# Row sums read one part later, DMA adds in every block, and x1 added by DMA, in a graph attention aggregation

### What does this kernel compute?

```python
mask = (adj > 0).astype(x.dtype)
for h in range(8):
    feats = x_normed @ kernels[h]
    diff = (feats @ attn_self[h])[:, None] - (feats @ attn_neigh[h])[None, :]
    dense = jnp.exp(-(diff * diff)) * mask
    dense = dense / (dense.sum(axis=1, keepdims=True) + EPS)
    outs.append(dense @ feats + biases[h])
x = x + relu(concatenate(outs, axis=-1))
```

### What does the change do?

The adds of `partial` by DMA and of `dve_partial` by VectorE run over all blocks of a part. `partial` is doubled by the parity of the part, and the totals are read in a `flush` after the third step of the next part (`FLUSH_AT = 2`); no sums are taken in a part's first three steps, and at most two turns in a step after that. ScalarE copies the sums out after the flush. A chunk's four mask tiles stay for both parts of the chunk. `x1` is added into `y` by an accumulating DMA, and VectorE only rectifies. `w` has seven slots, and the turning back comes every five steps.

```diff
-MASK_SLOTS = 2
+MASK_SLOTS = 4
-    WS = 8
+    WS = 7
-    TURN_AT, TURN_EVERY = 4, 6
+    TURN_AT, TURN_EVERY = 4, 5
-    DMA_ENDS = BLOCKS - 4
-    DVE_ENDS = BLOCKS - 2
+    FLUSH_AT = 2
...
-        partial = sb("partial", [P, CHAINS, 2, MC])
+        partial = sb("partial", [P, 2, CHAINS, 2, MC])
-        x1 = sb("x1", [P, MT, GH * F])
...
         def on_tensor(k):
-            return [a for a in range(GH) if not (k < DMA_ENDS and a in DMA_HEADS)
-                    and not (k < DVE_ENDS and k % 2 and a == DVE_HEAD)]
+            return [a for a in range(GH) if a not in DMA_HEADS and not (k % 2 and a == DVE_HEAD)]
         def sums_of_part():
...
-                while len(waiting) >= 2:
+                while k > FLUSH_AT and len(waiting) >= 2 and len(turns[k]) < 2:
                     turns[k].append(waiting[:2])
                     waiting = waiting[2:]
-            waiting += [(BLOCKS, DVE_HEAD)]
-            waiting += [(BLOCKS + 1 + i, a) for i in range(CHAINS) for a in DMA_HEADS]
-            while waiting:
-                turns[-1].append(waiting[:2])
-                waiting = waiting[2:]
...
         @block.sync
-            for i in range(MASK_SLOTS, STEPS // MASK_BLOCKS):
-                chunk, _, k = at(MASK_BLOCKS * i)
-                sp.wait_ge(masked, PAIRS * MASK_BLOCKS * (i - MASK_SLOTS + 1))
-                sp.dma_start(mask_tile[:, i % MASK_SLOTS, :, :], mask_dram[chunk, :, k:k + MASK_BLOCKS, :]
-                             ).then_inc(mask_loaded[i % MASK_SLOTS], 16)
+            for chunk in range(1, N // MC):
+                for i in range(MASK_SLOTS):
+                    used = (GROUPS * chunk - 1) * BLOCKS + (i + 1) * MASK_BLOCKS
+                    sp.wait_ge(masked, PAIRS * used)
+                    sp.dma_start(mask_tile[:, i, :, :], mask_dram[chunk, :, i * MASK_BLOCKS:(i + 1) * MASK_BLOCKS, :]
+                                 ).then_inc(mask_loaded[i], 16)
...
         @block.gpsimd
...
                 if k < CHAINS:
-                    if q:
-                        pool.wait_ge(w_used, BLOCKS * q)
-                    pool.dma_start(partial[:, chain, :, :], w[:, g % WS, DMA_HEADS[0]:GH, :]
-                                   ).then_inc(dma_added[chain], 16)
+                    if q >= 2:
+                        pool.wait_ge(flushed, q - 1)
+                    pool.dma_start(partial[:, q % 2, chain, :, :], w[:, g % WS, DMA_HEADS[0]:GH, :]
+                                   ).then_inc(dma_added[q % 2][chain], 16)
                     return
...
+            def add_x1(q):
+                chunk, group, _ = at(q * BLOCKS)
+                pool.wait_ge(y_ready, q + 1)
+                pool.dma_start(y[:, :, :], x1_view[chunk, group], accum_op=ALU.add).then_inc(x1_added, 16)
+            def store(q):
+                chunk, group, _ = at(q * BLOCKS)
+                pool.wait_ge(x1_added, 16 * (q + 1))
+                pool.dma_start(y_view[chunk, group], y[:, :, :]).then_inc(y_stored, 16)
             for q in range(PARTS):
-                for k in range(ADD_AT + 3 if q else DMA_ENDS):
-                    if k < DMA_ENDS:
-                        add(q * BLOCKS + k)
-                if q:
-                    pool.wait_ge(y_ready, q)
-                    chunk, group, _ = at((q - 1) * BLOCKS)
-                    pool.dma_start(y_view[chunk, group], y[:, :, :]).then_inc(y_stored, 16)
-                chunk, group, _ = at(q * BLOCKS)
-                pool.dma_start(x1[:, :, :], x1_view[chunk, group]).then_inc(x1_loaded, 16)
+                for k in range(BLOCKS):
+                    add(q * BLOCKS + k)
+                    if q and k == ADD_AT + 2:
+                        add_x1(q - 1)
+                    if q and k == ADD_AT + 5:
+                        store(q - 1)
+            add_x1(PARTS - 1)
+            store(PARTS - 1)
...
         @block.scalar
...
                     act.wait_ge(w_used, g - WS + 1 + LINGER)
-                    if (g - WS) % BLOCKS < DMA_ENDS:
-                        chain = (g - WS) % BLOCKS % CHAINS
-                        act.wait_ge(dma_added[chain], dma_adds(g - WS, chain))
+                    of, chain = (g - WS) // BLOCKS % 2, (g - WS) % BLOCKS % CHAINS
+                    act.wait_ge(dma_added[of][chain], dma_adds(g - WS, chain))
                     act.wait_ge(dve_added, dve_adds(g - WS))
...
+            def copy_sums(q):
+                act.wait_ge(flushed, q + 1)
                 act.activation(sumsT[:, :], psR[:, 0:HALF], ACT.Copy).then_inc(outT_copied, 1)
...
+                if behind == FLUSH_AT and q >= 1:
+                    copy_sums(q - 1)
...
         @block.vector
...
-            def add_x1(q):
-                dve.wait_ge(x1_loaded, 16 * (q + 1))
+            def rectify(q):
                 dve.wait_ge(biased, q + 1)
-                dve.scalar_tensor_tensor(out=y[:, :, :], in0=y[:, :, :], scalar=0.0, in1=x1[:, :, :],
-                                         op0=ALU.max, op1=ALU.add).then_inc(y_ready, 1)
+                dve.tensor_scalar(y[:, :, :], y[:, :, :], 0.0, None, ALU.max).then_inc(y_ready, 1)
...
         @block.tensor
...
+            def flush(q):
+                last = q * BLOCKS + BLOCKS - 1
+                for chain in range(CHAINS):
+                    pe.wait_ge(dma_added[q % 2][chain], dma_adds(last, chain))
+                    for u, a in enumerate(DMA_HEADS):
+                        half_sums(u, a, partial[:, q % 2, chain, a - DMA_HEADS[0], :], stop=(chain == CHAINS - 1 and u == 1))
+                pe.wait_ge(dve_added, dve_adds(last))
+                half_sums(0, DVE_HEAD, dve_partial[:, :], stop=True).then_inc(flushed, 1)
...
                 gather(g)
+                if q >= 0 and k == FLUSH_AT:
+                    flush(q)
+            flush(PARTS - 1)
```

More of the change, by code:

```diff
@@ L1077, in aggregate @@
         back_ready = sem("back_ready")
-        dve_added = sem("dve_added")
-        dma_added = [sem(f"dma_added{i}") for i in range(CHAINS)]
+        dve_added, flushed = sem("dve_added"), sem("flushed")
+        dma_added = [[sem(f"dma_added{parity}{i}") for i in range(CHAINS)] for parity in range(2)]
         nat_ready, eps_added, recip_ready, divided = sem("nat_ready"), sem("eps_added"), sem("recip_ready"), sem("divided")
-        biased, x1_loaded, y_ready, y_stored = sem("biased"), sem("x1_loaded"), sem("y_ready"), sem("y_stored")
+        biased, y_ready, x1_added, y_stored = sem("biased"), sem("y_ready"), sem("x1_added"), sem("y_stored")
         block = stack.enter_context(nc.Block())
@@ L1094, in dma_adds @@
             q, k = divmod(g, BLOCKS)
-            in_part = (DMA_ENDS - chain + CHAINS - 1) // CHAINS
-            return 16 * (in_part * q + (min(k, DMA_ENDS - 1) - chain + CHAINS) // CHAINS)
+            in_part = (BLOCKS - chain + CHAINS - 1) // CHAINS
+            return 16 * (in_part * (q // 2) + (k - chain + CHAINS) // CHAINS)
         def dve_adds(g):
             q, k = divmod(g, BLOCKS)
-            taken = min((k + 1) // 2, DVE_ENDS // 2)
-            return (DVE_ENDS // 2 - 1) * q + (max(taken - 1, 1) if taken else 0)
+            taken = (k + 1) // 2
+            return (BLOCKS // 2 - 1) * q + (max(taken - 1, 1) if taken else 0)
         def on_tensor(k):
-            return [a for a in range(GH) if not (k < DMA_ENDS and a in DMA_HEADS)
-                    and not (k < DVE_ENDS and k % 2 and a == DVE_HEAD)]
+            return [a for a in range(GH) if a not in DMA_HEADS and not (k % 2 and a == DVE_HEAD)]
         def sums_of_part():
@@ L1114, in sums_of_part @@
                 turns.append([])
-                while len(waiting) >= 2:
+                while k > FLUSH_AT and len(waiting) >= 2 and len(turns[k]) < 2:
                     turns[k].append(waiting[:2])
                     waiting = waiting[2:]
-            waiting += [(BLOCKS, DVE_HEAD)]
-            waiting += [(BLOCKS + 1 + i, a) for i in range(CHAINS) for a in DMA_HEADS]
-            while waiting:
-                turns[-1].append(waiting[:2])
-                waiting = waiting[2:]
+            assert not waiting
             assert all(k - unit[0] <= LINGER for k in range(BLOCKS - 1) for two in turns[k] for unit in two)
@@ L1153, in add @@
                     return
-                pool.wait_ge(dma_added[chain], dma_adds(g, chain) - 16)
-                pool.dma_start(partial[:, chain, :, :], w[:, g % WS, DMA_HEADS[0]:GH, :], accum_op=ALU.add
-                               ).then_inc(dma_added[chain], 16)
-            for q in range(PARTS):
-                for k in range(ADD_AT + 3 if q else DMA_ENDS):
-                    if k < DMA_ENDS:
-                        add(q * BLOCKS + k)
-                if q:
-                    pool.wait_ge(y_ready, q)
-                    chunk, group, _ = at((q - 1) * BLOCKS)
-                    pool.dma_start(y_view[chunk, group], y[:, :, :]).then_inc(y_stored, 16)
-                chunk, group, _ = at(q * BLOCKS)
```

(45 more changed lines are left out.)

### Where does the old version spend its time?

The page is one execution under the profiler, slowest core; times in us unless marked ns, Lnnn a source line. Parts: engine busy times, 40 slices in busy tenths (PEclk is TensorE's granted clock), DMA queues, the critical chain, the costliest instruction groups (busy, mean ns, idle before and its releaser), DMA issues. The chain is left out here.

```text
span 3282.1 us, 48076 instructions
## 1 busy us (share of the span) xinstructions
PE 3109.0 (95%) x17964; PEld 1179.7 (36%) x17964; DVE 2051.9 (63%) x2853; ACT 1427.3 (43%) x979; POOL 1063.9 (32%) x1046
## 2 busy tenths in 40 slices
PE   6886999999999999999897999999999999999998
PEld 2332444444444444444343222222222222222222
DVE  5553333333333333333246999999999999999997
ACT  2231111111111111111144777667676667667674
POOL 1114344444444444444342222222222222222222
PEclk8997999999999999999898999999999999999999
DMA  5887677667666776667421999888889899888887
GB/s 167 193 175 197 167 184 183 182 184 183 181 181 181 184 183 182 182 183 183 120 68 55 187 199 203 192 194 191 195 191 200 187 204 203 191 195 192 194 193 150
DMA packets 494413, 587.09 MB, mean 179 GB/s; under 512 B 362864, under 2 KB 362864, under 8 KB 494256
## 3 DMA queue, kind: packets, MB, share of 16 engines
q0 software_dynamic: 101456, 361.03, 48.5%
q1 hardware_dynamic: 392800, 223.94, 27.7%
HBM read 223.08 MB, written 41.94 MB: 81 GB/s over the span
## 5 line engine op out<-in xcount | busy, mean ns | idle before, releaser
L1214 DVE SCALAR_TENSOR_TENSOR w_w<-mask_tile,w_w 128x1024 f32<-128x1024 int8 x1024 | 1191.9, 1218 | 48.9 <-ACT w_w L1186 48.2
L1186 ACT ACTIVATE w_w<-w_psD,neg_unit 128x2048 f32<-128x2048 f32 x512 | 1007.6, 1968 | 416.8 <-PE w_psD L1296 415.9
L1310 PE MATMUL w_psO<-w_w,feats 128*64 128x512 f32 x4096 | 993.5, 606 | 0.0
L611 PE MATMUL a_psS<-hT_hi,a_gT 128*128 128x512 f16 x2048 | 619.7, 381 | 30.5 <-DMA a_gT<-g_dram 16.3
L1155 POOL DMA_DIRECT2D w_partial<-w_w x400 | 342.4, 856 | 794.4 <-DVE w_w L1214 737.8
L644 ACT ACTIVATE a_scores<-a_scores,a_neg_max 128x4096 f32<-128x4096 f32 x32 | 118.7, 3710 | 829.2 <-DVE a_neg_max L680 829.2
L674 DVE CUSTOM_DVE_ANT_0 a_scores<-a_psS,a_adj,a_row_scale 128x512 f32<-128x512 f32 x256 | 192.2, 751 | 398.0 <-PE a_psS L611 329.0
L575 POOL TENSOR_SCALAR a_flags<-a_strip 128x1024 int8<-128x1024 f32 x128 | 357.2, 2791 | 184.0 <-DMA a_strip<-adjT 181.1
L685 DVE SCALAR_TENSOR_TENSOR a_p_lo<-a_scores,a_p_hi 128x1024 f16<-128x1024 f32 x128 | 157.1, 1249 | 378.4 <-ACT a_p_hi L650 378.4
L1310 PEld LDWEIGHTS w_psO<-w_w,feats 128*64 128x64 f32 x4096 | 248.6, 136 | 397.5 <-issue 323.2
L611 PE MATMUL a_psS<-hT_lo,a_gT 128*128 128x512 f16 x1024 | 389.9, 381 | 0.0
(11 more groups left out here) (177 smaller groups left out, 2074.8 us busy)
## 6 DMA issues: line engine op xcount, KB each, us to landing
w_partial<-w_w POOLq DMA_DIRECT2D x448, 512.0 KB, 6.5
a_adj<-adj SPq DMA_DIRECT2D x128, 512.0 KB, 4.7
a_strip<-adjT POOLq DMA_DIRECT2D x128, 512.0 KB, 5.5
mask_tile<-mask_dram SPq DMA_DIRECT2D x64, 512.0 KB, 6.6
mask_dram<-a_flags POOLq DMA_DIRECT2D x128, 128.0 KB, 3.1
q_xh<-x SPq DMA_DIRECT2D x32, 256.0 KB, 3.3
q_xs<-x SPq DMA_DIRECT2D x32, 256.0 KB, 3.1
g_dram<-q_wq POOLq DMA_DIRECT2D x32, 256.0 KB, 3.1
```

What stands on the lines that cost most here:

```text
L611: mm = pe.matmul(psS[c % 2][:, :], gT[:, b.parity, g, t * P:(t + 1) * P], res[hT][:, t, c * TPC:(c + 1) * TPC, :], start=(i == 0), stop=(i ...
L1186: act.activation(w[:, slot, :, :], psD[:, :].rearrange("p (a m) -> p a m", a=GH), ACT.Exp, scale=res["neg_unit"][:, :]).then_inc(exped, 1)
L1214: dve.scalar_tensor_tensor(out=w[:, slot, heads, :], in0=mask_tile[:, i % MASK_SLOTS, g % MASK_BLOCKS, :].unsqueeze(1).broadcast_to([P, 2, ...
L1310: mm = pe.matmul(psO[pair][F * i:F * i + F, :], feats[:, k, F * head:F * head + F], w[:, slot, 2 * pair + i, :], start=(k == 0), stop=(k = ...
```

### How fast was the old version?

| | before |
|---|---|
| median of 3 runs (lowest to highest) | 3284.89 us (3278.14 to 3367.36) |
| the profiled execution's own time | 3283.7 us |
| span of its trace | 3282.1 us |
| TensorE busy | 3109.0 us (95%) |
| VectorE busy | 2051.9 us (63%) |
| ScalarE busy | 1427.3 us (43%) |
| GpSimd busy | 1063.9 us (32%) |
| mean granted TensorE clock | 0.982 |
| DMA | 587.09 MB, mean 179 GB/s |

### What did the forecast say?

TensorE was taken to set the aggregation's pace, with DMA transfers setting part of it: an estimated 91.4 us a part gains 10 us, the end costs 8; likeliest 3284 us, range 3262 to 3345.

### Did it help?

The edit hardly moved the run time (-0.28%).

The changed kernel took 3274.05 us (median of nine runs, 3269.35 to 3277.18), the kernel before 3283.74 us beside it. The ratio is 0.9972, with a 95% interval of 0.9962 to 0.9983: 0.3% faster, some 10 us. It leaves out one slow execution of the kernel before, of 3367.36 us.

A forecast was written before the change was run, and what follows sets the result against it.

The forecast's parts named there:

- TensorE's account: Aggregation: fewer turns of sums and a turn-back in an idle step win TensorE about 1.5 us a part, 24 in all.
- The flush, counted as four turns: Aggregation, next part's step that reads the totals: four turns of sums, a step of about 4.06 us.
- Turning back every five steps: Aggregation: one turn-back a part now falls into an idle step and hides some 0.2 us.
- the transfers were to take back 0.9 us a part: Aggregation: DMA queue's 34 transfers and two masks need 90.1 us; estimated part 91.4 us, against 90.5 from TensorE alone.
- The end: Last part: the flush's wait (about 1.5 us) and x1 added by DMA (6.5 us) cost 8 us.
- The x1 add: Kernel's end: adding x1 by DMA ahead of the store puts another 6.5 us in line.
- The flush's wait: Last part: its last add lands 6.5 us after issue and the flush waits for it, about 1.5 us.
- The rival named: Aggregation: full queues stretch chains, exponential waits for slots; 96 us a part, kernel 3357 us; slower by over 2%: 0.14.

### Why was the prediction partly right?

The measured 3274 us lie in the forecast range, and faster by under 2% was within what was called likeliest; but the gain was 10 us where 1 was forecast (2 by the terms of its sum), and that total hid two misses of opposite sign. The main cause of the outcome: TensorE sets the pace of the aggregation, and the change takes 1.6 us of its work and idle time out of each of the sixteen parts (91.96 to 90.34 us), 24.5 us from the aggregation's first distances to the last block's sums; the end of the kernel, where nothing is left to hide a DMA, gives 14.7 us back. About 10 us had been forecast for the first and 8 for the second, so that the total came so near is in part luck.

- **TensorE's account held.** The prediction counted a part's turns of row sums (two units each, a unit one head of one block) and its steps without any, and got 1.5 us a part, 24 us in all. Measured were 1.6 and 24.5, and TensorE's matmuls had no wait for VectorE, the other engine that was busy nearly throughout. The flush, counted as four turns, holds three and a half; its step took 4.05 us where 4.06 was forecast. The split was a little off: the sums bring 1.23 us (with the sums put back as before and all else changed, a part took 91.57 us, against 90.34), where 1.3 was forecast. Turning back every five steps brings 0.37 (mean parts of 91.96 and 91.59 us) where 0.2 was forecast: in a full step a turn-back adds 0.49 us, but it makes a step that would idle only 0.13 longer, 2.68 us instead of 2.55. That one number alone, put into the kernel before, made the kernel 3278.3 us, against 3282.8 beside it.

- **The step that failed: the transfers were to take back 0.9 us a part** ("an estimated 91.4 us a part"). They took 0.1: the mean part is 90.44 us. With every add cut to half its columns, the part stayed at 90.34 us, though the rate fell from 210 to 117 GB/s. The prediction had priced a transfer at 2.56 us by sharing out the queue's packet time, and got a demand of 90.1 us a part. But packet time isn't capacity: its share stood at 1.03 after the change, and at 1.05 with the masks loaded for every part, where the engines moved 219 GB/s. The Trainium skill, in Perfetto Trace Analysis under "Identifying the Most-Contended Engine", warns that occupancy misleads for DMA, as there are 16 engines; the trace agrees, with a share of 1.03 in a stretch that TensorE paces. What the prediction feared is close, though: two mask loads more per part, priced at 3 us, did lengthen it by 1.05, mostly in TensorE's waits for late adds (12.4 us between 1895 and 3220 us, against 0.6), and the kernel to 3289.6 us. So keeping the masks for both parts of a chunk, which gains nothing by itself, is what lets the four further adds a part stay hidden.

- **The end was mis-sized**, 8 us forecast against 14.7. The x1 add was forecast at 6.5 us, and the gap between rectification and store grew by 6.0 (0.3 to 6.3); VectorE's shorter instruction gave 0.5 back (1.23 to 0.69 us). With the last part's x1 loaded early and added by VectorE the end lost 5.5 us and the kernel took 3266.2 us. The flush's wait was forecast at 1.5 us, but the stretch from the last block's sums to the copy of the sums grew by 7.0. TensorE waited 5.3 us of it for the last two adds (3.84 and 1.44), and its matmuls ran slower there, as told below. The forecast has no term for a queue that is behind when the part ends: GpSimd waited 2.22 and 1.60 us for earlier adds to land and issued the last one only at 3238.0, 1.3 us ahead of the last block's sums, and TensorE's wait for it ended at 3246.3, some 8 us after its issue. With the last part's adds ended four blocks early, the 7.0 us went, and the kernel took 3269.9 us. The last 0.9 us lie between the issue of the last store and the end, and their cause stays open.

- **The clock was not in the sum.** With TensorE's waits of 3.84 and 1.44 us in the last flush, its granted clock fell to 0.65 in that stretch and to 0.50 (1.2 GHz) in the next. Behind the second wait 16 matmuls of the sums took 1.93 us, where 1.07 is their time at the full clock, and each round of turning back took 1.84 us instead of 1.48: 1.4 us more in four rounds. The Trainium skill, in TensorE: Matmul & The Clock Gate under "HAM oscillation — how this bites in real kernels", has waits for DMA between bursts of matmuls as what throttles TensorE; here the trace agrees: with the last adds ended early, and so without the wait, the clock in the turning back was 0.94, as in the kernel before.

- **The rival named** (chains stretching, seven slots holding up the exponential, 96 us a part) did not come. ScalarE waited 113.7 us for DMA adds between 1895 and 3220 us, but inside time in which it was ahead of TensorE anyway: TensorE's waits for ScalarE came to 34.0 us there, and to 34.3 with the halved adds, for which ScalarE waited 8.0 us.

### What carries over to other kernels?

Price asynchronous transfers by what the pacing engine waits for, not by their packet time: a DMA share near 1 may still hide almost entirely (0.1 us a part here), and a run with a little more traffic shows how far the edge is. When work moves from the pacing engine to a queue, follow the last part separately: what is hidden fifteen times is paid once in full at the end, and an exception for the last part (an early load, an earlier end of the adds) can have it back; 5.5 and 7.3 us here, each tried alone and not together. And where a step idles for another engine, small periodic work costs less in it than in a full step.

### What was not expected of the hardware?

The share of DMA packet time goes above 1 (1.03, 1.05), and doesn't follow the bytes: with every add cut to half its columns the rate fell to 0.56 (117 of 210 GB/s), the share only to 0.68 (0.70 of 1.03). And two waits of TensorE, 3.84 and 1.44 us, were followed by a turning back that ran wholly at half the clock (granted clock 0.50).
